# Moving three attention maxima on VectorE in a fused graph and mixture-of-experts kernel

### Which function is being tuned?

```python
x = x + _L0_gnn_ref(_layernorm(x), adj, ...)         # graph attention within a block
x = x + _L0_ffn_ref(_layernorm(x), ..., edge_index)  # edge softmax over 16384 nodes -> gates of 4 experts
x = x + _L1_gnn_ref(_layernorm(x), adj, ...)         # masked attention of 8 heads, then a feed-forward
x = x + _L1_ffn_ref(_layernorm(x), ...)              # shared expert plus top 2 of 8 experts
```

```python
scores = jnp.einsum('bhqd,bhkd->bhqk', q * scale, k)
scores = jnp.where(allowed[:, None], scores, -jnp.inf)
attn = jax.nn.softmax(scores, axis=-1)               # the row maxima are taken here
ctx = jnp.einsum('bhqk,bhkd->bhqd', attn, v)
x = _layernorm(x + attn_out, ln1_g, ln1_b)
ff = jax.nn.relu(x @ W1.T + b1) @ W2.T + b2
x = _layernorm(x + ff, ln2_g, ln2_b)
```

### What does the change do?

The order of three of the four maxima on VectorE, and of two of the four groups of exponentials on ScalarE, is another. `greatest(0)` stands behind the residual and moments of F instead of ahead of them. `greatest(1)` stands ahead of the joint Newton iteration instead of behind it, and `exp(1)` ahead of the normalisation of F that needs Newton's result. `greatest(2)` and `exp(2)` stand behind `other_groups(3)` instead of ahead of it. TensorE's program and every operation stay as they were.

```diff
@@ act (ScalarE)
                 if D:
                     probs_T(AD, d, "PT0a", TD, pT)
                     probs_T(AD, d, "PT0b", TD, pT)
+                    exp(1)
                 if F:
                     act.wait_ge(VF.sem, VF.at(f_, "norm3"))
...
-                if D:
-                    exp(1)
                 first_group(3)
...
+                other_groups(3)
                 if D:
                     exp(2)
-                other_groups(3)
-                if D:
                     probs_T(AD, d, "PT2a", TD, pT)
@@ vec (VectorE)
                 first_group(2)
-                if D:
-                    greatest(0)
                 if F:
                     vec.wait_ge(AF.sem, AF.at(f_, "n2"))
...
                     moments(cF, lambda q: at_block(f_, q), mv_two[:, 0:Q, :])
+                if D:
+                    greatest(0)
                 if H:
                     vec.wait_ge(TH.sem, TH.at(h, "down"))
...
                     moments(cE, lambda q: a1[:, q * P:(q + 1) * P], mv_two[:, Q:2 * Q, :])
+                if D:
+                    greatest(1)
                 if E or F:
                     newton(cN, mv_two[:, :, 1], ...)
...
-                if D:
-                    greatest(1)
                 first_group(3)
                 if D:
                     context(VD, cD, d, 0, TD)
-                    greatest(2)
                 other_groups(3)
                 if D:
+                    greatest(2)
                     context(VD, cD, d, 1, TD)
```

### What did one profiled run look like?

One profiled execution on the slowest core, in us unless ns is written; L12 is line 12 of the kernel. 1 busy time (PEld: TensorE's weight loads), 2 busy tenths in 40 slices (PEclk: granted clock), 3 DMA queues, 4 the chain that ended last, 5 costly groups with the idle time before them and its releaser, 6 DMA issues.

```text
span 5561.7 us, 110311 instructions
## 1 busy us (share of the span) xinstructions
PE 4239.6 (76%) x26354; PEld 2997.3 (54%) x26418; DVE 3556.5 (64%) x9822; ACT 2184.4 (39%) x4483; POOL 2699.4 (49%) x2719
## 2 busy tenths in 40 slices
PE   1777777777337888888888888888888887159993
PEld 1555555555225566656566565656656565137772
DVE  8898878887546767676766767676676764102223
ACT  1555555554202344334333433434343344024441
POOL 0000000000277777777667566766676637755552
PEclk8888878888656777777777777777777777579997
DMA  3010000010533333333333333333333322244447
GB/s 114 31 36 31 31 35 29 31 36 27 98 59 64 69 65 71 62 70 63 62 64 63 68 61 69 62 67 61 63 68 63 68 53 82 80 123 140 139 140 229
DMA packets 461605, 395.62 MB, mean 71 GB/s; under 512 B 136734, under 2 KB 361838, under 8 KB 460542
## 3 DMA queue, kind: packets, MB, share of 16 engines
q1 hardware_dynamic: 236478, 183.37, 11.3%
q0 software_dynamic: 86656, 68.38, 11.2%
q10 hardware_dynamic: 137920, 137.36, 8.7%
HBM read 259.90 MB, written 96.50 MB: 64 GB/s over the span
## 4 chain that ended last, share of the span: by engine, by line
PE 38%; DVE 29%; issue 15%; POOL 7%; ACT 5%; DVEq 4%; DMA 2%; ACTq 1%; SPq 0%; POOLq 0%
PE p L1363 5%; PE pS L1167 4%; DVE spare L1404 4%; POOL columns L653 4%; PE pS L1009 3%; POOL xslot L668 3%; PE psG L1356 2%; PE pS L1356 2%; PE p L1132 2%; PE p L1021 2%; DVE X L1845 2%; PE psG L1115 2%; PE p L1179 1%; PE p L985 1%; PE p L1174 1%
## 5 line engine op out<-in xcount | busy, mean ns | idle before, releaser
L653 POOL DMA_INDIRECT columns<-node_rows,spare x2048 | 2095.1, 1023 | 771.8 <-issue 767.8
L1404 DVE TENSOR_TENSOR spare<-spare 128x2048 f32<-128x2048 f32 (+1 forms) x442 | 748.9, 1745 | 33.7 <-ACT spare L703 27.1
L617 POOL PARTITION_ALL_REDUCE gmall<-gmx x1 | 2.3, 2312 | 1395.8 <-DVE gmx L1591 1395.8
L1115 PE MATMUL psG<-dm,words 128*128 x6939 | 326.9, 170 | 178.4 <-DVE words L1695 107.0
L1132 PE MATMUL p<-spare,Og 128*128 x2304 | 378.4, 212 | 63.7 <-DVE spare L1767 34.4
L1115 PEld LDWEIGHTS psG<-dm,words 128*128 (+1 forms) x6939 | 290.1, 100 | 246.1 <-issue 221.5
L679 POOL DMA_INDIRECT yrows<-big,small x288 | 282.8, 982 | 270.5 <-DVE sm L1948 198.2
L695 ACT ACTIVATE spare<-p 128x512 f32<-128x512 f32 x256 | 153.0, 598 | 663.3 <-PE p L1174 629.5
L1179 PE MATMUL p<-vext,spare 128*128 128x17 f32 x2048 | 348.2, 317 | 75.3 <-DVE bufC L1791 42.3
L1179 PEld LDWEIGHTS p<-vext,spare 128*128 128x128 f32 x2048 | 341.7, 260 | 106.0 <-issue 105.4
L1690 DVE SCALAR_TENSOR_TENSOR Og<-ring_dst,pair_base,iota_rel 128x1152 bf16 x256 | 363.6, 1420 | 14.0 <-issue 14.0
(11 more groups left out here) (441 smaller groups left out, 8742.4 us busy)
## 6 DMA issues: line engine op xcount, KB each, us to landing
spare<-dst_line ACTq DMA_DIRECT2D x259, 288.0 KB
spare<-in_m_W SPq DMA_DIRECT2D x148, 256.0 KB, 2.9
expert_rows<-yb SPq DMA_DIRECT2D x32, 1024.0 KB, 4.3
columns<-node_rows,spare POOLq DMA_INDIRECT x2048
yb<-expert_rows ACTq DMA_DIRECT2D x32, 1024.0 KB
ring<-columns SPq DMA_DIRECT2D x256, 126.0 KB
columns<-xslot SPq DMA_DIRECT2D x74, 264.0 KB, 3.3
spare<-yrows SPq DMA_DIRECT2D x32, 512.0 KB, 8.8
```

Of the source, the lines that this page charges most:

```text
L653: pool.indirect_dma_start(out=columns[:, k, :], out_offset=None, in_=node_rows, in_offset=bass.IndirectOffsetOnAxis(ap=gidx[:, k:k + 1], a ...
L1115: m = pe.matmul(d8[:, bass.ds(g % 2, 1), k * 8:(k + 1) * 8].rearrange("p o f -> p (o f)"), OT[:, bass.ds(g % 2, 1), k * P:(k + 1) * P].rea ...
L1404: m = vec.tensor_tensor(y[o], x[0], x[1], op)
```

### How fast was the old version?

| what | value |
|---|---|
| time, median of three runs | 5562.12 us (5562.02 to 5573.74) |
| the profiled execution, its own time | 5563.39 us |
| the profiled execution, span | 5561.7 us |
| TensorE matmul busy | 4239.6 us (76%) |
| VectorE busy | 3556.5 us (64%) |
| GpSimd busy | 2699.4 us (49%) |
| ScalarE busy | 2184.4 us (39%) |
| granted TensorE clock, mean | 0.767 of full |
| VectorE idle before the maxima (L1785), 1700 to 4600 us | 217.8 us, 89 times |

### What happened to the run time?

Slower: a run takes 0.79% more time than it did.

| | before | after |
|---|---|---|
| median of three runs | 5562.12 us | 5609.98 us (5609.25 to 5610.72) |
| ratio to before, 95% interval | | 1.0079 [1.0056, 1.0102] |
| span of the profiled execution | 5561.7 us | 5607.6 us |
| TensorE matmul busy | 4239.6 us | 4308.5 us |
| VectorE busy | 3556.5 us | 3551.2 us |

The kernel became slower by 0.8%. The same work is done, but TensorE's matmuls last longer in sum: by 68.9 us, more than the 45.9 us by which the span grew, so TensorE's idle time fell. The maxima mark the loop: one line each from the views of their source line, before and after, with the first and last start.

What follows compares the result with a forecast made beforehand. TensorE was taken as the busiest engine, its 62.9 us of waits for exponentials as the ceiling of direct gain. Gains less losses averaged 0.7 us over some 31 iterations, 22 us, giving 5540 us, range 5500 to 5580 us.

Steps and rivals of the forecast that it cites:

- The first move: Residual ahead of maximum 0 on VectorE: fills 2.26 us of idling, maximum 0 about 1.8 us later, 0.3 us reaches the groups.
- The second move: Maximum 1 on VectorE starts at 3109.3 without awaiting Newton; exponentials 1 end near 3112.8, before TensorE asks at 3114.4.
- its 2.57 us wait: TensorE's pause for exponentials 1 in the iteration looked at, claimed to vanish as they end before TensorE asks.
- the 22 us forecast: Whole gain claimed for the attention loop: 0.7 us kept per iteration, averaged over some 31 iterations.
- The 62.9 us that TensorE stood still for exponentials: TensorE's 32 waits for late exponentials in the 2,900 us attention stage, taken as ceiling of the direct gain.
- The third move: VectorE runs the 4.7 us edge group before maximum 2, which ends near 3124.6 not 3122.46; exponentials 2 near 3126.8 not 3126.35.
- 2.47 us of idle time: VectorE's idling ahead of maximum 2 before the change, claimed to go as it runs straight into the edge group.
- Strongest way to the other side: VectorE's unbroken run ends every iteration, exponentials 2 come 0.5 us later: 5578 us; slower by over 0.2% given chance 0.18.

### Why was the prediction wrong?

The prediction said 5540 us, faster by 0.4%; the kernel took 5609.98 us, slower by 0.8% [1.0056, 1.0102].

**The main cause** is the order of ScalarE's program between exponentials 1 and exponentials 2 (those of the second and the third of a chunk's four blocks, counted from 0): two other engines now want results of it sooner, and it delivers them later. With maximum 1 ahead of Newton, ScalarE's normalisation, which needs Newton, ends later (26.4 instead of 24.3 us after VectorE's first edge group of block 2, in one iteration), and behind it in fixed order stand a DMA issue, the issue of the next index row, and the copy of block 1's first transposed half. TensorE is held for the copy: in the mean of 27 iterations in the middle of the loop it began 3.1 us after its transposes had ended, where before it began at once, and the 27 small matmuls of the edge group behind it took 1.75 instead of 0.82 us. VectorE, whose last edge group now stands ahead of maximum 2, stood 1.8 us for the row in each of these iterations, and not at all before. With all three moves kept and only the row's issue put ahead of that normalisation (which brings the copy forward too, to 0.6 us behind its transposes), the kernel took 5554.13 us, ratio 0.9965 [0.9951, 0.9979]: the loss was gone.

Point by point:

- *The first move (maximum 0 behind the residual of F) fills VectorE's idle time and brings about 0.3 us; maximum 0 comes 1.8 us later without harm.* Right. Maximum 0 came 1.7 us later in one iteration, and the sum of the shared expert behind it waited 3.22 us for TensorE. The next edge group came 0.8 us later in that iteration, but 0.3 us sooner in the mean of the 27 (12.8 instead of 13.1 us). The kernel with the second move alone took 1.0053, with the first two 1.0022: beside the second move the first is no part of the loss. Beside the third it was not taken out.
- *The second move (maximum 1 ahead of Newton, exponentials 1 ahead of the normalisation) ends exponentials 1 before TensorE asks, so its 2.57 us wait goes.* The wait went: block 1's transposes started without one, 2.5 us sooner in the mean (24.3 instead of 26.8 us). But the step from there to a gain for TensorE failed. Its next half of transposes needs the copy, and in ScalarE's program the copy stood behind the normalisation and both issues, which the prediction did not follow; the copy began at 28.5 us, where it had begun at 27.9. With the second move alone the kernel took 5604.68 us (1.0053 [1.0036, 1.0070]) and TensorE stood 2.20 us for the copy in one iteration; with only the copy put ahead of the issues it took 5529.01 us (0.9929 [0.9913, 0.9946]). A gain larger than the 22 us forecast was there.
- *The 62.9 us that TensorE stood still for exponentials are the ceiling of the gain, and 0.7 us of them is kept in each iteration.* This sum failed too: it holds waits alone, with no term for matmuls that last longer. TensorE's matmuls were busy for 68.9 us more and the span grew by 45.9 us, so that its idle time fell. The 27 small matmuls alone took 0.9 us more in each iteration. Clock was lost besides. In one iteration with the second move alone TensorE was granted 0.50 of its clock, 1.2 of 2.4 GHz, in the 5 us around context 1 (the product of block 1's probabilities with its values) behind the wait for the copy, and context 1 took 3.59 us; with the copy early the grant was 0.94 and it took 1.95 us. The Trainium skill ("TensorE: Matmul & The Clock Gate", Part 1, What's actually happening) says that the throttled state is the default and that activity releases it; the rows of these two iterations agree, 0.50 after a wait of 2.20 us and 0.94 without one. In the mean of 27 iterations the difference is smaller: from block 2's transposes to maximum 3 TensorE's stretch took 5.2 us at a grant of 0.53 with the copy late, and 4.6 us at 0.61 with it early (4.4 us at 0.65 before the change, 5.2 us at 0.54 after it). Nor does the half clock always follow a pause: in one iteration of the changed kernel the grant fell from 1.00 to 0.50 between the small matmuls and context 1, with idle times of 0.16 and 0.20 us alone. What made it fall there stays open.
- *The third move (maximum 2 and exponentials 2 behind the last edge group) delays maximum 2 by the 4.7 us of an edge group, less 2.47 us of idle time, and exponentials 2 by some 0.45 us.* The term was mis-sized: 4.7 us is the group with its index row landed. In one iteration, from the end of context 0 (3144.68 us in the trace) to maximum 2 (3151.17), it took 6.5 us, 2.16 of them idle for the row, whose issue had moved from 26.9 to 28.9 us after block 2's first edge group while the group that uses it moved from 33.6 to 30.7. Counted from the same point, maximum 2 came 4.9 us later, and exponentials 2 ended at 39.8 instead of 36.6 us, 3.2 us later. In the mean of the 27 iterations they ended 1.4 us later with all three moves and 0.9 us later with the third alone, which took 1.0028 [1.0018, 1.0039].
- *Strongest way to the other side: VectorE's unbroken run makes exponentials 2 late by 0.5 us each, 5578 us.* The right place with too small a size: exponentials 2 were later by 1.4 us in the mean, and the reason, the late row, was not named. Left alone, that way cost the most: all three moves with the copy early and the row later still took 5649.62 us, 1.0153 [1.0133, 1.0174], with 110.3 us of waits for rows.

How the 48 us divide between copy and row can't be said, as the two ended almost together. In the mean of the 27 iterations of the changed kernel exponentials 2 ended at 38.0 us and block 2's transposes started at 38.1, so the row's path was last; with the third move put back exponentials 2 ended at 34.5 us, and yet the transposes started at 37.3, late behind the copy. So taking away either one alone leaves the other: putting back the third move left 1.0022, and taking away the copy's delay alone made the row worse.

### What carries over to other kernels?

When a step is moved forward on one engine, follow what it releases through the other engines' programs to the next step that the critical engine needs, and count what stands ahead of that step in fixed order, DMA issues included. A group that is moved forward must bring its loads forward: look at when its data was issued and landed, not at how long it lasted when the data had long been there. A small copy that a critical engine awaits belongs ahead of issues that nobody awaits yet. Where the issue is awaited as well, the same reordering costs: it took 1.24 points off the kernel with the second move alone, and added 0.74 to the kernel with all three.

### What did the runs show of the hardware that was not expected?

Two DMA issues held the activation behind them for far longer than they last. From the first issue (3141.41 us in the trace) to the copy (3144.80) ScalarE passed 3.4 us. The two issues took 0.42 and 0.35 us of it; much of the rest is its sequencer's work on the row's address and on the next loop bound, among it two register loads of 0.60 and 0.28 us. The Trainium skill ("DMA: Bandwidth & Descriptors", Issuing engines are not separate DMA queues) calls the sequencer's time to start a DMA "usually small relative to the DMA itself". The trace agrees for the issue itself: 0.35 us, against 4.1 us from its end (3144.07) to VectorE's use of the row (3148.21). For a copy of 0.60 us that another engine awaits, 3.4 us were not small.

The 27 small matmuls took 0.82 us where nothing held TensorE's program just before, and 1.75 us behind a late copy, whatever the granted clock. Views of the windows around them, before the change, after it, with the second move alone, and with that move and the copy early (the last three figures are granted clock, DMA share, GB/s):

```profile
3121.90:3122.80 0.90, 0.87 (x31) 0.78 (x28) 0.56 (x1) 0.90 (x3) 0.59 (x2) 1.00 0.08 7
```

```profile
3147.00:3148.80 1.80, 1.75 (x27) 1.41 (x27) 0.59 (x2) 1.80 (x6) 1.42 (x2) 1.00 0.92 87
```

```profile
3241.90:3243.80 1.90, 1.83 (x29) 1.55 (x27) 1.14 (x4) 1.90 (x5) 1.46 (x2) 0.50 0.86 97
```

```profile
3200.70:3201.60 0.90, 0.88 (x31) 0.79 (x28) 0.55 (x1) 0.90 (x3) 0.60 (x2) 1.00 0.77 119
```

They took 1.75 us at a grant of 1.00 and at 0.50, and 0.82 us with DMA traffic (a share of 0.77) and nearly without (0.08), so neither the clock nor the traffic explains it. In the slow case they start in groups of three, some 0.15 us from group to group, as the program's loop computes one address for each three; in the fast case one starts every 0.025 us. That TensorE's program prepares such matmuls ahead, and loses that lead at a wait, fits these rows; it was not tried by itself.
